# Last stage of a four-layer kernel: combining spread over a pass, one norm of finished rows per batch, pair sums for group scores, another order of units

**Profiler page.** How to read it: one execution, slowest core, us unless ns; L and a number is a source line. 1 busy time by engine, 2 the same in 40 slices (tenths; PEclk the granted TensorE clock), 3 DMA queues, 4 the chain that set the end, 5 groups by cost and what they waited for, 6 DMA issues and landing times.

```text
span 2082.5 us, 35170 instructions
## 1 busy us (share of the span) xinstructions
PE 1873.1 (90%) x11584; PEld 1639.3 (79%) x11584; DVE 1410.1 (68%) x3516; ACT 861.7 (41%) x1550; POOL 709.2 (34%) x611
## 2 busy tenths in 40 slices
PE   7999998259999974999999999999989989989997
PEld 6888886149999974878878878878878878878876
DVE  4788887334444436786786786786786786787666
ACT  3444453232322324345445445435445435434433
POOL 4145465510000013245145145145145145144033
PEclk8999999579999986999999999999999999999999
DMA  3522331032222332012112112112113112111011
GB/s 111 198 99 99 117 102 47 26 121 82 84 87 81 100 108 83 26 47 82 37 47 83 35 48 83 32 51 82 31 52 82 31 52 80 33 52 52 11 42 61
DMA packets 92598, 144.59 MB, mean 69 GB/s; under 512 B 14287, under 2 KB 72743, under 8 KB 91569
## 3 DMA queue, kind: packets, MB, share of 16 engines
q1 hardware_dynamic: 79120, 111.26, 16.0%
q0 software_dynamic: 13344, 31.64, 5.9%
HBM read 103.48 MB, written 48.79 MB: 73 GB/s over the span
## 4 chain that ended last, share of the span: by engine, by line
PE 39%; DVE 13%; issue 6%; ACT 3%; POOL 2%; DMA 0%; DVEq 0%; ACTq 0%; POOLq 0%
PE c_ps L118 8%; PE c_ps L120 7%; PE c_ps L119 7%; PE c_ps L127 3%; PE c_ps L128 3%; PE c_ps L129 3%; PE c_ps L1733 2%; POOL c_place L1299 2%; PE c_ps L1794 2%; PE c_ps L1795 1%; PE c_ps L1796 1%; DVE c_neg_max L1579 1%; DVE c_tmp L97 1%; DVE c_shared_place L1647 1%; DVE c_place L1560 1%
## 5 line engine op out<-in xcount | busy, mean ns | idle before, releaser
L1299 POOL TENSOR_TENSOR c_place<-c_shared_place,c_place 128x512 fp32r<-128x512 f32 x256 | 328.9, 1309 | 383.4 <-DVE c_shared_place L1647 225.7
L1290 POOL DMA_INDIRECT c_gathered<-expert_results,c_slots x112 | 112.6, 1006 | 366.9 <-DVE c_pre L1489 346.7
L1647 DVE SCALAR_TENSOR_TENSOR c_shared_place<-c_ps,c_shared_place 128x512 f32<-128x512 f32 x256 | 170.3, 683 | 34.4 <-ACT c_shared_place L1429 34.3
L127 PE MATMUL c_ps<-c_downT_hi,c_place 128*128 128x256 f32 x512 | 151.6, 296 | 16.9 <-POOL c_place L1299 16.9
L118 PE MATMUL c_ps<-c_place 128*128 128x256 f32 (+1 forms) x520 | 149.3, 287 | 18.0 <-DVE c_place L1665 10.9
L1437 ACT ACTIVATE c_place<-c_shared_place 128x512 fp32r<-128x512 f32 x128 | 80.3, 630 | 184.9 <-DVE c_shared_place L1647 183.9
L119 PE MATMUL c_ps<-c_place 128*128 128x256 f32 (+1 forms) x520 | 147.9, 284 | 0.0
L120 PE MATMUL c_ps<-c_place 128*128 128x256 f32 (+1 forms) x520 | 147.8, 284 | 0.0
L1386 ACT ACTIVATE c_shared_place<-c_ps,c_shift_s 128x1024 f32<-128x1024 f32 x64 | 71.5, 1117 | 178.8 <-DVE c_shift_s L1583 178.8
L128 PE MATMUL c_ps<-c_downT_lo,c_place 128*128 128x256 f32 x512 | 144.6, 282 | 0.0
L129 PE MATMUL c_ps<-c_downT_hi,c_place 128*128 128x256 f32 x512 | 144.0, 281 | 0.0
(11 more groups left out here) (354 smaller groups left out, 6063.0 us busy)
## 6 DMA issues: line engine op xcount, KB each, us to landing
c_x2T<-score_rows SPq DMA_DIRECT2D x64, 512.0 KB, 5.4
a_xT_raw<-xT SPq DMA_DIRECT2D x8, 1024.0 KB, 6.8
a_x_rows<-x SPq DMA_DIRECT2D x8, 1024.0 KB, 5.4
x_rows<-a_x SPq DMA_DIRECT2D x8, 1024.0 KB
c_pre<-x_rows SPq DMA_DIRECT2D x8, 1024.0 KB, 5.7
out<-c_x SPq DMA_DIRECT2D x16, 512.0 KB, 3.0
expert_rows<-a_zeros POOLq DMA_DIRECT2D x7, 1024.0 KB, 15.6
b_win_raw<-w_in SPq DMA_DIRECT2D x7, 1024.0 KB, 8.2
```

What stands on the lines that cost most here:

```text
L127: pe.matmul(out, lh, rh, start=False, stop=False)
L1290: pool.indirect_dma_start(rows[:, a, :], None, d["ys"], bass.IndirectOffsetOnAxis(ap=slots[:, a, t:t + 1], axis=0), bounds_check=TRASH + P ...
L1299: pool.tensor_tensor(hid_lo[:, place, :], square[:, place % RING, :], f32(hid_hi[:, place, :]), ALU.subtract).then_inc(hid_split, 1)
L1647: v.scalar_tensor_tensor(square[:, place % RING, :], ps[:, s_bank(unit, k - lag), :], 0.0, factor, ALU.max, ALU.mult).then_inc(s_free, 1)
```

**Starting point.**

| | before |
|---|---|
| median of 3 runs | 2082.2 us (2081.97 to 2084.44) |
| profiled execution, own time | 2084.28 us |
| its span in the trace | 2082.5 us |
| mean granted TensorE clock | 0.955 |
| TensorE matmul busy | 1873.1 us (90%) |
| VectorE busy | 1410.1 us (68%) |
| ScalarE busy | 861.7 us (41%) |
| GpSimd busy | 709.2 us (34%) |

**Task.**

```python
def _L1_attn_ref(X, W_q, W_k, W_v, b_q, b_k, b_v):
    Q, K, V = X @ W_q + b_q, X @ W_k + b_k, X @ W_v + b_v
    A = jax.nn.softmax(jnp.einsum('bsd,btd->bst', Q, K) / math.sqrt(256), axis=2)
    return jnp.einsum('bst,btv->bsv', A, V)

def _L1_ffn_ref(x, gate, corr_bias, w1, w2, fc1_w, fc2_w, up_w, down_w):
    scores = jax.nn.sigmoid(xf @ gate.T)                 # 8 experts
    sfc = scores + corr_bias
    group_scores = jax.lax.top_k(sfc.reshape(N, 2, 4), 2)[0].sum(-1)
    ...                                                  # the better group stays, the other is set to 0
    sel = jax.lax.top_k(sfc, 2)[1]
    top_scores = normalised scores of sel
    lat = xf @ fc1_w.T
    comb = sum over sel of top_score * (relu2(lat @ w1[e].T) @ w2[e].T)
    return comb @ fc2_w.T + relu2(xf @ up_w.T) @ down_w.T

x = _layernorm(x + _L0_attn_ref(x, ...))
x = _layernorm(x + _L0_ffn_ref(x, ...))
x = _layernorm(x + _L1_attn_ref(x, ...))
x = _layernorm(x + _L1_ffn_ref(x, ...))
```

**Patch.**

- `ORDER` is another: v and score units alternate at the start; up (0,0) stands ahead of mix 7; combine 4 to 7 stand among the expert units and combine 0 to 3 in the attention part; the second half of rows is normed and turned after up (0,1).
- V lies at another place in the shared buffer (beside q, where expert rows come later), so that the hidden rows of up (0,0) may be written before mix 7 has read V.
- Four buffers in place of two for gathered rows (`GATHER`).
- Finished rows: `ln4`, `norm4` and the half-size `tail` are replaced by one norm chain and eight ScalarE norms for all 1024 rows in the next pass, after turn 2, with statistics and scales of their own; both stores wait until then. After the last pass the eight norms follow at the end.
- `norm_x2` for the next batch runs in expert (1,1), two tiles a chunk, where it ran one tile a chunk in expert (0,1) and (1,0).
- Group scores: the largest sum of two of four is taken as the largest of four cross sums, and the sums of the larger and of the two pairs; four fewer chained steps for each half.

```diff
...
     HALVES = 2
     PARTS = 2
     CHUNKS = EXPERTS // PARTS
-    ORDER = [("q", 0), ("q", 1), ("q", 2), ("q", 3), ("keep", 0), ("v", 0), ("v", 1), ("keep", 1),
-             ("score", 0), ("v", 2), ("v", 3), ("turn", 0), ("score", 1), ("tail", 0), ("mix", 0), ("combine", 0), ("turn", 1),
-             ("score", 2), ("score", 3), ("mix", 1), ("turn", 2), ("combine", 1), ("score", 4), ("mix", 2), ("turn", 3), ("combine", 2),
-             ("score", 5), ("mix", 3), ("turn", 4), ("ln3", 0), ("score", 6), ("mix", 4), ("turn", 5), ("combine", 3), ("norm3", 0),
-             ("score", 7), ("mix", 5), ("turn", 6), ("x3T", 0), ("combine", 4), ("mix", 6), ("turn", 7), ("gate", 0), ("combine", 5),
-             ("gateT", 0), ("mix", 7), ("ln3", 1), ("latent", 0), ("up", (0, 0)), ("scoreT", 0), ("combine", 6), ("norm3", 1),
-             ("combine", 7), ("up", (0, 1)), ("ln2", 0), ("x3T", 1), ("expert", (0, 0)), ("gate", 1), ("expert", (0, 1)), ("gateT", 1),
-             ("comb", 0), ("up", (1, 0)), ("scoreT", 1), ("out", 0), ("latent", 1), ("up", (1, 1)), ("ln4", 0), ("expert", (1, 0)),
-             ("expert", (1, 1)), ("comb", 1), ("x2T", 0), ("x2T", 1), ("out", 1)]
-
+    ORDER = [("q", 0), ("q", 1), ("q", 2), ("q", 3), ("v", 0), ("score", 0), ("v", 1), ("score", 1), ("turn", 0), ("keep", 0), ("v", 2), ("v", 3),
+             ("score", 2), ("mix", 0), ("turn", 1), ("keep", 1), ("combine", 0), ("score", 3), ("mix", 1), ("turn", 2), ("tail", 0),
+             ("score", 4), ("mix", 2), ("turn", 3), ("combine", 1), ("score", 5), ("mix", 3), ("turn", 4), ("ln3", 0),
+             ("score", 6), ("mix", 4), ("turn", 5), ("combine", 2), ("norm3", 0), ("score", 7), ("x3T", 0), ("mix", 5), ("turn", 6), ("combine", 3),
+             ("gate", 0), ("latent", 0), ("mix", 6), ("gateT", 0), ("turn", 7), ("up", (0, 0)), ("mix", 7), ("scoreT", 0), ("up", (0, 1)),
+             ("ln3", 1), ("norm3", 1), ("expert", (0, 0)), ("combine", 4), ("x3T", 1), ("expert", (0, 1)), ("gate", 1), ("combine", 5), ("comb", 0),
+             ("gateT", 1), ("up", (1, 0)), ("out", 0), ("latent", 1), ("scoreT", 1), ("combine", 6), ("up", (1, 1)), ("expert", (1, 0)),
+             ("combine", 7), ("ln2", 0), ("expert", (1, 1)), ("comb", 1), ("x2T", 0), ("x2T", 1), ("out", 1)]
 
     V_COUNT = {"q": 1, "v": 2, "mix": 1, "turn": 2, "x3T": 2, "gate": 1, "gateT": 1, "scoreT": 1, "latent": 1, "x2T": 2, "comb": 1, "out": 2}
     HI_COUNT = {"q": 1, "v": 1, "turn": 2, "x3T": 2, "latent": 1, "comb": 1, "x2T": 2}
...
         S_EACH += S_COUNT.get(unit[0], 0)
     HIDDEN = 2 * EXPERTS
     RELU_RING, RING = 2, 4
-    GATHER = 2
+    GATHER = 4
     PRE_STEPS = TILES + NORM_STEPS
-    ROUTE_STEPS = 2 + 8 + 3 + TOP_STEPS + 5
+    ROUTE_STEPS = 2 + 4 + 3 + TOP_STEPS + 5
     CONSTS = 3 + EXPERTS
 
     with ExitStack() as ctx:
...
         WIDE = C + 2
         wqT_hi, wqT_lo = (place[:, j * CH * C:(j + 1) * CH * C].rearrange("p (c n) -> p c n", c=CH) for j in range(2))
         wkT_hi, wkT_lo = (place[:, 2 * SEQ + j * CH * WIDE:2 * SEQ + (j + 1) * CH * WIDE].rearrange("p (c n) -> p c n", c=CH) for j in range(2))
-        v_hi, v_lo = (place[:, (8 + 2 * j) * SEQ:(10 + 2 * j) * SEQ].rearrange("p (t c) -> p t c", c=C) for j in range(2))
+        v_hi, v_lo = (place[:, (4 + 2 * j) * SEQ:(6 + 2 * j) * SEQ].rearrange("p (t c) -> p t c", c=C) for j in range(2))
         probT_hi, probT_lo = (place[:, (12 + j) * SEQ:(13 + j) * SEQ].rearrange("p (t s) -> p t s", s=P) for j in range(2))
         hid_hi, hid_lo = (place[:, 8 * j * SEQ:8 * (j + 1) * SEQ].rearrange("p (k s) -> p k s", s=HALF) for j in range(2))
 
...
         gathered = sb("gathered", [P, GATHER, 2, C])
         slots, gates = sb("slots", [P, 2, TILES], U32), sb("gates", [P, 3, TILES])
         stats, scale, shift, tmp = sb("stats", [P, TILES, 6]), sb("scale", [P, TILES]), sb("shift", [P, TILES]), sb("tmp", [P, 2, TILES])
+        out_stats, out_scale, out_shift = sb("out_stats", [P, TILES, 6]), sb("out_scale", [P, TILES]), sb("out_shift", [P, TILES])
         pre_stats, pre_scale, pre_shift = sb("pre_stats", [P, TILES, 6]), sb("pre_scale", [P, TILES]), sb("pre_shift", [P, TILES])
 
         expd, score, choice = (sb(n, [P, HTILES, EXPERTS]) for n in ("expd", "score", "choice"))
...
                     sp.dma_start(score_rows[:, bass.ts(j, 2 * HALF)],
                                  d["score_rows"][bass.ds(2 * b + h, 1), bass.ts(j, 2 * HALF)].to_broadcast([P, 2 * HALF])).then_inc(scores_in[j], 16)
 
-            def store(b, h):
-                sp.wait_ge(out_done, 2 * b + h + 1)
-                sp.dma_start(d["out"][bass.ds(b * SEQ + h * HALF, HALF), :].rearrange("(t p) c -> p t c", p=P),
-                             x3[:, bass.ts(h, HTILES), :]).then_inc(out_stored, 16)
+            def store(b):
+                for h in range(HALVES):
+                    sp.wait_ge(out_done, 2 * b + h + 1)
+                    sp.dma_start(d["out"][bass.ds(b * SEQ + h * HALF, HALF), :].rearrange("(t p) c -> p t c", p=P),
+                                 x3[:, bass.ts(h, HTILES), :]).then_inc(out_stored, 16)
 
             def body(b, end):
                 if not end:
...
                     load_slots(b + 1)
                     load_rows(b + 1)
                 if not is_first(b):
-                    store(b - 1, 1)
+                    store(b - 1)
                 spread_scores(b, 0)
                 spread_scores(b, 1)
-                store(b, 0)
 
             load_slots(0)
             sp.dma_start(wqT_raw, d["wqT1"].rearrange("(a p) n -> p a n", p=P)).then_inc(wqk_in, 16)
...
             with sp.Fori(1, BATCHES - 1) as b:
                 body(b, False)
             body(BATCHES - 1, True)
-            store(BATCHES - 1, 1)
+            store(BATCHES - 1)
             sp.wait_ge(out_stored, 32 * BATCHES)
 
         @block.gpsimd
...
 
             def tail(b):
 
-                act.wait_ge(ln_chain, (4 * b + 4) * NORM_STEPS)
-                for t in range(HTILES, TILES):
-                    last = normed(x3, x3, t, scale, shift)
-                last.then_inc(out_done, 1)
-
-            def norm4(b, t):
-
-                if t == 0:
-                    act.wait_ge(ln_chain, (4 * b + 3) * NORM_STEPS)
-                norm = normed(x3, x3, t, scale, shift)
-                if t == HTILES - 1:
-                    norm.then_inc(out_done, 1)
+                act.wait_ge(ln_chain, (3 * b + 3) * NORM_STEPS)
+                for h in range(HALVES):
+                    for t in range(HTILES * h, HTILES * (h + 1)):
+                        last = normed(x3, x3, t, out_scale, out_shift)
+                    last.then_inc(out_done, 1)
 
             def body(b, end):
                 def copy_hi(unit, g, out, func=ACT.Copy, **kw):
...
                         for g in range(2):
                             copy_hi(unit, g, probT_hi[:, 4 * g:4 * g + 4, :].rearrange("p t s -> p (t s)"))
                     elif kind == "norm3":
-                        act.wait_ge(ln_chain, (4 * b + j + 1) * NORM_STEPS)
+                        act.wait_ge(ln_chain, (3 * b + j + 1) * NORM_STEPS)
                         if not is_first(b):
                             act.wait_ge(out_stored, 32 * b)
                         for t in range(HTILES * j, HTILES * (j + 1)):
...
                                     act.wait_ge(s_free, s_upto(b, unit, k - lag))
                                     act.activation(hid_hi[:, place, :], square[:, place % RING, :], ACT.Copy).then_inc(hid_hi_done, 1)
 
-                            if k < CHUNKS and unit in (("expert", (0, 1)), ("expert", (1, 0))) and not end:
-                                norm_x2(b + 1, CHUNKS * j[0] + k)
-                            elif k < CHUNKS and unit == ("expert", (1, 1)):
-                                norm4(b, k)
+                            if k < CHUNKS and unit == ("expert", (1, 1)) and not end:
+                                norm_x2(b + 1, 2 * k)
+                                norm_x2(b + 1, 2 * k + 1)
 
             act.wait_ge(wqk_in, 32)
             act.activation(wqT_hi, wqT_raw, ACT.Copy, scale=SCALE).then_inc(wqk_hi_done, 1)
...
                 half = bass.ts(h, HTILES)
                 norm_scale(v, chain, pre_stats[:, half, :], pre_scale[:, half], pre_shift[:, half], tmp[:, :, half])
 
-            def scale_half(b, which, h):
-
-                chain = Chain(v, ln_chain, (4 * b + which) * NORM_STEPS)
+            def scale_half(b, h):
+
+                chain = Chain(v, ln_chain, (3 * b + h) * NORM_STEPS)
                 half = bass.ts(h, HTILES)
-                v.wait_ge(stats_done, HTILES * (4 * b + which + 1))
+                v.wait_ge(stats_done, 2 * TILES * b + HTILES * (h + 1))
                 norm_scale(v, chain, stats[:, half, :], scale[:, half], shift[:, half], tmp[:, :, half])
                 assert chain.n == NORM_STEPS, chain.n
 
             def tail(b):
-                scale_half(b, 3, 1)
```

(41 more changed lines are left out.)

**After the run.** Slower: a run takes 1.2% more time than it did.

| | before | after |
|---|---|---|
| median of runs | 2083.29 us (2074.77 to 2087.02, 10 runs) | 2108.28 us (2101.55 to 2117.67, 9 runs) |
| ratio after / before | | 1.0122, 95% interval 1.0103 to 1.0140 |
| span of the profiled execution | 2082.5 us | 2108.4 us |
| last stage, first q matmul to the end of the span | 1268.6 us | 1295.5 us |
| one pass, mean of passes 2 to 7 | 157.4 us | 161.2 us |

What follows compares the result with a forecast made beforehand. TensorE was taken to bound the last stage. Gaps gave 4.3 us a pass, 34 us in eight passes, and the end cost 2 us: 2082 - 34 + 2 = 2050 us, 8 times in 10 between 2022 and 2081.

Steps and rivals of the forecast that it cites:

- TensorE bounds the last stage, at most 10.2 us of a pass can go.: Last stage: TensorE busy 147.17 of 157.40 us a pass; only its 10.2 us idle can go, 82 us over eight passes.
- The 1.48 us before turn 0 go, since v 1 and score 1 lie in between.: Before turn 0 in each pass: the 1.48 us gap was expected to go, counted as 1.5 us.
- Up (0,1) waited 3.34 us; 2.3 us of it go, and 1 us is left in front of mix 7.: Before up (0,1): norm chain moved behind it, route shortened, up (0,0) as filler; 2.3 us gained, about 1 us left.
- The 0.98 us before the first expert unit go.: Before the expert units: the 0.98 us gap goes, since VectorE's two combines there move elsewhere; counted as 1.0 us.
- The gap of 1.80 us behind GpSimd in expert (0,0) stays.: Before the first product with downT: 1.80 us stays, since expert (0,0) follows up (0,1) with nothing in between.
- smaller gaps: Gaps beyond the four large ones: a little more gain, taking the sum from 3.8 to 4.3 us a pass.
- The eight norms cost 1 us of new gap.: ScalarE's eight norms in a row, 4.2 us behind a chain, delay the exponential of score 4: 1 us lost a pass.
- strongest way to slower: Norms delay exponentials 4 us, missing filler before expert (0,0) costs 3 us: 2 us a pass slower, 2100 us; slower 0.12.
- the sum: Gains and losses of a pass: 1.5 + 2.3 + 1.0 - 1.0 = 3.8 us, 4.3 us with smaller gaps.
- Eight norms for four at the very end, 2 us more: After the last pass: eight norms stand where four stood, adding 2 us once.

**Why the prediction was wrong.**

The prediction was 2050 us, faster by 1.5%; measured were 2108.3 us, slower by 1.2%.

**The main cause** of the slowdown is the run of eight ScalarE norms of finished rows, put behind turn 2. Every engine works through one list in order, so the exponential of score 4 and the copies of turn 3 stood behind 4.05 us of norms. TensorE waited 2.19 us before mix 3 in each of seven passes and in six of them ran most of mix 3 at half the clock, 1.5 us longer. This stretch took 23.17 us instead of 19.50; all others together came out at +0.2 us a pass. With this part alone in the kernel before, the time was 1.05% above before (1.0069 to 1.0141), of the 1.22% of the whole change. With the norms in two runs of four in the changed kernel, the wait was 0.21 us and the time fell by 12 us.

**The second cause** is why the rest of the change gained nothing. It took 5.3 us a pass out of the middle and the first half of the experts, and gave back 4.53 us in the second half and 1.0 us at the start. VectorE's work had only been moved: route of the second half (5.9 us) now ran between comb 0 and the evictions of up (1,0), and combine 7 and a norm chain (6.3 us) ahead of those of expert (1,1). With that route cut to its first three steps and a copy, the second half was 3.0 us a pass shorter and the time 26 us less; with combines 6 and 7 moved ahead of comb 0 it was 2.05 us shorter and the time 10 us less. With the combines moved and the norms split, the kernel took 2078.4 us, level with before (0.9974 to 1.0008).

Step by step:

- "TensorE bounds the last stage, at most 10.2 us of a pass can go." Nothing speaks against it: of all the kernels that were run, the one with the combines moved and the norms split had the shortest pass, 0.7 us below before.
- "The 1.48 us before turn 0 go, since v 1 and score 1 lie in between." Wrong. The gap went from turn 0 to v 3 and grew to 1.76 us. V 3 takes the PSUM banks that turn 0 wrote, and their copies wait on ScalarE behind the exponential of score 1. The filler covered the wait for turn 0's input and exposed the wait for its banks: +1.0 us a pass in place of -1.5. The Trainium skill, Perfetto Trace Analysis, section Identifying Performance Opportunities, says that the same gap repeating on the engine that should be saturated can mean too few SBUF or PSUM buffers for the next tile; this gap, in every pass at the same place and behind a bank, agrees.
- "Up (0,1) waited 3.34 us; 2.3 us of it go, and 1 us is left in front of mix 7." Right: no wait is left before up (0,1), and 0.96 us stand before mix 7 in every pass.
- "The 0.98 us before the first expert unit go." Right. They stood in the pass that the prediction was read from; in most others up (0,1) ran longer at the lower clock instead, at the same sum.
- "The gap of 1.80 us behind GpSimd in expert (0,0) stays." It fell to 0.83 us. GateT 0 and mix 6, which had 0.9 us each, now have none, and x3T 0 has 0.95. So these stretches gained 5.3 us, for 3.3 us forecast and 0.5 us for smaller gaps.
- "The eight norms cost 1 us of new gap." The mechanism was named and its size was wrong, 3.67 us in the stretch. The prediction set 4.2 us of norms against the matmuls at hand, and left out that ScalarE has the exponential (1.1 us) and two copies (1.1 us) still to do, and VectorE a split, before mix 3 may start, and that TensorE then runs slower. Its strongest way to slower had this part at 4 us, nearly right, but with 3 us more before expert (0,0), where nothing was lost; that its 2100 us came near the measured time is in part luck.
- The failed step: beside these norms, the sum stopped at expert (0,0). It asked which waits go, and not where the work in front of them went. Combine 6 and 7, `ln2` and route of the second half had all moved behind comb 0. In the kernel before that half had waits of under 1 us and so stood in no row; the sum put it at nothing, and it cost 4.53 us a pass.
- "Eight norms for four at the very end, 2 us more": right, 12.4 us passed behind the last matmul for 10.4 before. The last pass as a whole took 3.8 us more.

A pass was forecast 4.3 us shorter and came out 3.9 us longer. Of these 8.2 us, 4.5 are the second half, 2.7 the norms and 2.5 the start of the pass, less 1.5 gained beyond the forecast in the middle.

What stays open: whether comb 1's wait is due to VectorE's chain alone or also to ScalarE's two norms for each chunk; no run parts them. It is open too why splitting the norms took 12 us off the time where the profile shows 19, and whether route put back ahead of comb 0 would give the 3.0 us of leaving most of it out. The executions of one kernel spread over 8 to 16 us, so the gains of single edits are known from the timing to some 4 to 6 us each, and to tenths only in one profiled execution.

**What to carry to other kernels.**

When work is moved off the wait at hand, look at the place that it goes to, even if that place shows no wait: in lists that each engine walks in order, the engine's slack there decides, and it was used up by 6 us of small VectorE steps in front of the evictions. A batch of off-path work on a half-idle engine should be cut into pieces no longer than the slack at each place: ScalarE was 41% busy, and eight norms in a row held up TensorE where four and four did not. And where filler is put into a gap, ask which buffer the filler needs.

**What the runs showed of the hardware.**

- In or behind a gap of 1.8 to 3.3 us in otherwise dense matmuls TensorE's granted clock often fell to its lower level, 0.5 of full speed: behind 3.3 us before up (0,1) in six of eight passes of the kernel before, behind 2.19 us before mix 3 in six of seven of the changed one, and there also behind 1.76 us at v 3 in three and behind 1.8 us within expert (1,0) in one. It didn't fall behind every such gap: in one pass of the kernel before it stayed full behind 3.34 us, and with the merged norms alone it fell behind the 2.18 us before mix 3 in two passes of seven. The Trainium skill, TensorE: Matmul & The Clock Gate, section What's actually happening, says that the gate follows how busy TensorE has been recently. By that rule, the trace agrees.
- Such a fall made the matmuls behind the gap about 1.5 us longer, at up (0,1) in two passes up to 2.7 us. Whether that costs time depends on what comes next: a pass of the changed kernel took 159.5 us without it at mix 3 and 160.8 us or more with it; a pass of the kernel before took 157.3 us with it at up (0,1) and 157.4 us without it.
- With the gap before mix 3 gone, the clock fell at expert (1,0) in two passes for one, and with the combines moved as well at v 3 or score 2 in six passes for three. Removing a gap thus brought back the lost clock only in part.
- Executions of one kernel differ in how often the clock falls: the spread of 2089 to 2104 us with the norms split goes along with mean granted clocks of 0.958 to 0.951.
- VectorE stood still for 2.31 us after the first q eviction with nothing to wait for that the profile shows, while 8 KB came on the instruction queue q14, in a kernel that differs by a few instructions from one that doesn't do so. The Trainium skill, DMA: Bandwidth & Descriptors, section Queues, rings and completion order, lists row 14 as internal to the runtime, refill among its uses; the profile's name for q14, "instruction", agrees. What sets the moment of such a fetch isn't shown by any run.
- A VectorE step on 128x4 or 128x8 numbers that waits for the one before takes 0.20 us from start to start: the sixteen steps of a norm chain took 2.9 us on 128x4 and 3.5 us on 128x8, as long as four or five evictions of 128x512 (0.68 us each).
